# Second attention block of a fused cross-attention kernel: head outputs moved from SBUF to SBUF without a round through DRAM, and the first layer norm fed chunk by chunk

## The chip, the cores and the metric

The kernel runs on one core of one Trainium2 chip. The metric is the device time of one execution in microseconds; the median of three runs of the kernel before is given below. Lower is better. About 0.2% of the time (4.5 us) is what repeated runs of this kernel can tell from no change.

## The reference

Two layers run one behind the other on `x` [8, 100, 512] with a context `ctx` [8, 361, 512]. The first ("L0") is two cross-attentions with 16 heads of width 128 and one extra key and value per head, then an MLP. The second ("L1") is one masked cross-attention with 16 heads of width 32, then an MLP.

```python
# L0, for n in (1, 2):
h  = layer_norm(x, ln_n)
qh = (h @ wq_n + bq).reshape(b, q, 16, 128)
kh = concat(ctx @ wk_n + bk, bias_k);  vh = concat(ctx @ wv_n + bv, bias_v)
x  = x + softmax(qh @ kh.T / sqrt(128)) @ vh @ wo_n + bo
x  = x + gelu(layer_norm(x) @ w_fc1 + b_fc1) @ w_fc2 + b_fc2
# L1:
q, k, v = layer_norm(x) @ q_w + q_b, ctx @ k_w + k_b, ctx @ v_w + v_b   # 16 heads of 32
x = x + softmax(where(mask, q @ k.T / sqrt(32), -max)) @ v @ cproj_w + cproj_b
x = x + gelu_tanh(layer_norm(x) @ fc_w + fc_b) @ proj_w + proj_b
```

## The kernel before

It is written engine by engine, by hand: each engine has one in-order program, and semaphores join them. Activations lie transposed, 128 features on the partitions in 4 chunks (`c`) of 400 columns; 400 columns (`ROWS`) are the 4 batches x 100 rows of one half of the batch. Every product that needs it is made from a high and a low part, so each 128-deep step is three matmuls (`split_mms`, L872). ACT writes the high part (`high`, L1269), DVE the low part (`low` and `rest`, L1538 and L1542). SyncE (SP) issues every transfer, in the order of its program, and a wait in it holds all that stands behind. GpSimd (POOL) splits the weights (L791, L793) as they come through a stage of 3 tiles.

**The start.** `x` of the first half comes in one transfer of 800 KB. PE takes its mean (`first_mean`, L886), DVE centres it (`norm_centre`, L1568), ACT squares it (L1275), PE takes the variance (`first_var`, L892), ACT the root (`norm_std`, L1287), DVE the reciprocal (`norm_rstd`, L1584) and the scaled value (`norm_scale`, L1591), ACT and DVE the two parts of `hT`. Behind `first_var` PE makes the keys of heads 0 and 1 (12 matmuls each), then the queries of head 0, which wait for the whole norm. Then comes the loop over the units `n` (one head of one batch); unit `n` makes the keys of head `n`, the logits of `n-1` and the turned probabilities of `n-3`, and the queries of heads 1 to 3 lie between. All queries go through one PSUM bank, so each waits for DVE's low part of the one before.

**Block L1.** It runs in 34 steps `s` of 4 units `i` each (one unit is one head of one batch; a step is 4 heads of one batch, 4 steps are a batch). On PE step `s` holds: in each unit the turned probabilities (L1140, three units behind) and one matmul of logits (L1129); in units 0 and 1 the key projections of step `s+3` (6 matmuls each); in units 0 to 2 the sums over the values of step `s-2` (`pT,v`, 3 matmuls each); and in three steps of four, in units 2 and 3, one tile of the value projection (`w,ctxT`, 6 matmuls of 512 columns each). Steps 10 to 13 hold the queries of the second half too, and step 19 (`S_CPROJ`) the output projection of the first half (`project1(0, c)`), 12 matmuls in each unit.

The logits of a 32-wide head are one matmul over 96 rows (two parts and a cross part), so keys and queries are laid out anew by transfers. The keys go from `kT` to DRAM (`save_k`, L631) and come back in three transfers into `k3` (`load_k`, L641), which has two buffers: `load_k(s)` waits for the logits of step `s-2`. The 4 heads of a step leave PE as a tile `heads_out` (it is named `qs` in the rows), high part by ACT, low part by DVE (`y_lo`); it must come into `attnT` (the memory of `qT`) with each head in its own 100 columns. `save_heads` writes it to `y_parts` in DRAM (L646), `load_heads` reads it back in 4 transfers (L656). ACT may write the next `heads_out` only when `save_heads` has landed (`y_out`). For the second half `load_heads` waits until `project1(0, ...)` has read `attnT` (L653). In step `s` SP does, in this order:

```python
load_k(s + 1); save_heads(s - 3); save_k(s + 2)
...            # context, mask, queries of a batch, each in one step of four
load_heads(s - 3); load_jobs(...)     # weights
```

The last tile goes straight from SBUF to SBUF (`move_heads`, L664). `load_jobs` issues weight tiles up to a due time (`job_list`); its wait for POOL's split of the tile three places before is a wait of SP.

Of the kernel before, what the change touches and what calls it, by code (L numbers as in the profile page):

```python
# [12 lines left out]
ACT = mybir.ActivationFunctionType  # L13
# [4 lines left out]
P = 128  # L18
# [9 lines left out]
HG = 4  # L28
# [94 lines left out]
def job_list():  # L123
# [6 lines left out]
    for h in range(HG):  # L130
        add(-1, "k", 0, h)
        add(-1, "q", 0, h)
# [85 lines left out]
def build(nc, T, out):  # L218
# [8 lines left out]
    y_dram = nc.dram_tensor("y_parts", [NS, P, 2, ROWS], F32, kind="Internal").ap()  # L227
    q_dram = nc.dram_tensor("q_parts", [BATCH, P, 2, 4, LQ], F32, kind="Internal").ap()

    with ExitStack() as ctx:  # L230
# [60 lines left out]
        attnT, heads_out = qT, qs[1]  # L291
# [97 lines left out]
        S.y_out = sem("y_out")  # L389
# [13 lines left out]
        S.cN_lo = sem("cN_lo")  # L403
        S.x_in = [sem(f"x_in{k}") for k in range(2)]
# [94 lines left out]
        def norm_buffer(li):  # L499
            return 1 if li in (5, 9) else 0  # L500
# [11 lines left out]
        def hT_free(li):  # L512
# [3 lines left out]
            return {5: (S.s_mm, NU), 6: (S.up_mm, FF), 7: (S.q1_mm, 4), 8: (S.q1_mm, 8), 9: (S.c_mm, 2 * DC)}[li]  # L516
# [11 lines left out]
        def o_bank(G, c):  # L528
            return bank[O_LAST[c] if G == GN - 1 else M_BANK]

# [40 lines left out]
        def _(sp):  # L571
# [72 lines left out]
            def save_heads(t):  # L644
                sp.wait_ge(S.y_lo, t + 1)
                sp.dma_start(y_dram[t], f32(heads_out[:])).then_inc(S.y_out, 16)  # L646

            def load_heads(t):

                b, j = divmod(t, 4)  # L650
                sp.wait_ge(S.y_out, 16 * (t + 1))
                if b >= NB:
                    sp.wait_ge(S.c_mm, DC)  # L653
                for i in range(HG):
                    r, a = slice(i * HD1, (i + 1) * HD1), j * ROWS + b % NB * LQ
                    sp.dma_start(f32(attnT[r, :, a:a + LQ]), y_dram[t, r, :, i * LQ:(i + 1) * LQ]).then_inc(S.at_in, 16)  # L656

            def move_heads(t):

                b, j = divmod(t, 4)  # L660
                sp.wait_ge(S.y_lo, t + 1)
                for i in range(HG):
                    r, a = slice(i * HD1, (i + 1) * HD1), j * ROWS + b % NB * LQ
                    sp.dma_start(f32(attnT[r, :, a:a + LQ]), f32(heads_out[r, :, i * LQ:(i + 1) * LQ]))\  # L664
# [26 lines left out]
            sp.dma_start(xT[:, 0], T["x"][0]).then_inc(S.x_in[0], 16)  # L691
# [1270 lines left out]
```

## Time and profile before

| | us |
|---|---|
| median of 3 runs (2258.48 to 2263.29) | 2259.57 |
| the profiled execution | 2256.24 |
| its span (first to last instruction) | 2254.4 |
| PE busy | 2166.6 (96%) |
| DVE busy | 1571.2 (70%) |
| ACT busy | 1216.6 (54%) |
| POOL busy | 895.8 (40%) |
| block L1, from its first logits to the last value sums | about 1788 to 2101 |

The profiled execution took 1.8 us more than its span, and was 3.3 us under the median. Matmuls are pipelined and their ends are modelled, so short gaps can hide in a busy PE.

### The profile page before, as it was taken

How to read it: one execution, taken by the hardware profiler on the slowest of the kernel's cores; microseconds unless marked ns; L12 is line 12 of the kernel's file. 1: busy time of each engine (PE TensorE's matmuls, PEld its weight loads, DVE VectorE, ACT ScalarE, POOL GpSimd, SP SyncE). 2: the span in 40 equal slices, each digit the busy share in tenths (PEclk: the TensorE clock that was granted, in tenths of full speed). 3: DMA queues.
4: the chain of work that ended last, by engine and by line, in shares of the span. 5: the costliest groups of instructions: out<-in, count | busy, mean ns of one | idle time of the engine just before them, and what ended most of it. 6: DMA issues, size and time to landing. Idle time of an engine off the chain costs nothing.

```text
span 2254.4 us, 36915 instructions
## 1 busy us (share of the span) xinstructions
PE 2166.6 (96%) x12468; PEld 2099.9 (93%) x12468; DVE 1571.2 (70%) x3635; ACT 1216.6 (54%) x2900; POOL 895.8 (40%) x836
## 2 busy tenths in 40 slices
PE   7999999999999999999999999999999899888999
PEld 6999999999999999999999999998999888877999
DVE  6777688777778877776887777787455488668241
ACT  4555465555555555555555555555355476557343
POOL 4314444241444424134442423442577332231476
PEclk9999999999999999999999999999999999998999
DMA  4646454554645555464555546454443668665344
GB/s 137 137 90 136 102 126 102 109 136 85 149 97 120 102 121 127 82 151 101 113 103 125 122 86 148 104 111 81 114 146 108 175 187 222 183 173 167 101 121 115
DMA packets 162311, 282.68 MB, mean 125 GB/s; under 512 B 35408, under 2 KB 92880, under 8 KB 162128
## 3 DMA queue, kind: packets, MB, share of 16 engines
q1 hardware_dynamic: 162128, 280.32, 53.1%
q8 instruction: 105, 1.72, 0.3%
q14 instruction: 78, 0.64, 0.1%
HBM read 237.56 MB, written 29.47 MB: 118 GB/s over the span
## 4 chain that ended last, share of the span: by engine, by line
PE 79%; DMA 6%; POOL 4%; DVE 3%; SPq 3%; ACT 3%; issue 2%; ACTq 0%; POOLq 0%; DVEq 0%
PE bank L872 74%; DMA y_parts<-qs 3%; PE bank L960 3%; POOL mring L793 2%; SPq L656 2%; DMA ctxN_raw<-in_ctx 2%; SPq L641 1%; DVE ln_c L1591 1%; POOL mring L791 1%; DVE lnb L1584 1%; POOL ln_c L847 1%; PE bank L1140 0%; DMA stage<-in_fb 0%; ACT prob L1381 0%; DVE hT L1538 0%
## 5 line engine op out<-in xcount | busy, mean ns | idle before, releaser
L872 PE MATMUL bank<-ctxT,kring 128*128 128x362 f32 x3456 | 629.7, 330 | 1.1 <-DVE ctxT L1542 1.1
L872 PEld LDWEIGHTS bank<-ctxT,kring 128*128 128x128 f32 x3456 | 587.9, 190 | 3.3 <-issue 1.6
L791 POOL TENSOR_SCALAR mring<-stage 128x512 fp32r<-128x512 f32 x263 | 185.0, 704 | 864.5 <-PE bank L872 696.0
L793 POOL TENSOR_TENSOR mring<-stage,mring 128x512 fp32r<-128x512 f32 x325 | 447.0, 1376 | 110.7 <-ACT mring L1269 88.7
L872 PE MATMUL bank<-pT,ctxN 128*128 128x400 f32 (+1 forms) x2304 | 471.2, 352 | 0.2 <-DVE U L1542 0.2
L872 PEld LDWEIGHTS bank<-pT,ctxN 128*128 128x128 f32 (+1 forms) x2304 | 408.7, 189 | 1.7 <-issue 0.5
L872 PE MATMUL bank<-hT,mring 128*128 128x400 f32 x1608 | 322.1, 350 | 15.2 <-DVE hT L1538 9.0
L872 PEld LDWEIGHTS bank<-hT,mring 128*128 128x128 f32 x1608 | 296.6, 190 | 22.3 <-issue 13.2
L872 PE MATMUL bank<-U,mring 128*128 128x400 f32 x1536 | 303.2, 348 | 8.1 <-issue 6.3
L872 PEld LDWEIGHTS bank<-U,mring 128*128 128x128 f32 x1536 | 275.3, 188 | 10.3 <-issue 7.9
L1269 ACT ACTIVATE kT<-bank,cols 128x361 fp32r<-128x361 f32 (+1 forms) x288 | 160.7, 558 | 214.2 <-PE bank L872 214.2
L1542 DVE TENSOR_TENSOR ctxN<-ctxN_raw,ctxN 128x384 fp32r<-128x384 f32 x256 | 189.8, 745 | 78.6 <-ACT ctxN L1269 78.6
L1269 ACT ACTIVATE U<-bank 128x400 fp32r<-128x400 f32 x256 | 127.8, 499 | 147.1 <-PE bank L872 145.1
L1542 DVE TENSOR_TENSOR U<-bank,U 128x400 fp32r<-128x400 f32 x256 | 146.2, 571 | 76.1 <-ACT U L1269 75.0
L1620 DVE TENSOR_SCALAR_CACHE_REDUCE prob<-bank 100x362 f32<-100x362 f32 x256 | 135.2, 528 | 88.0 <-PE bank L872 88.0
L1317 ACT ACTIVATE prob<-prob,stat 100x362 f32<-100x362 f32 x256 | 151.2, 591 | 78.2 <-DVE prob L1620 78.2
L1269 ACT ACTIVATE pT<-bank 128x300 fp32r<-128x300 f32 x384 | 160.1, 417 | 57.6 <-PE bank L960 37.6
L1542 DVE TENSOR_TENSOR pT<-bank,pT 128x300 fp32r<-128x300 f32 x384 | 175.8, 458 | 9.1 <-ACT pT L1269 8.8
L1269 ACT ACTIVATE ctxN<-ctxN_raw 128x384 fp32r<-128x384 f32 x256 | 131.6, 516 | 82.3 <-DMA ctxN_raw<-in_ctx 82.3
L872 PE MATMUL bank<-kT,qT 128*100 128x362 f32 x768 | 169.2, 328 | 4.3 <-DVE kT L1538 4.2
L1538 DVE SCALAR_TENSOR_TENSOR kT<-bank,cols,kT 128x361 fp32r<-128x361 f32 (+1 forms) x288 | 168.3, 584 | 5.0 <-ACT kT L1269 5.0
L872 PE MATMUL bank<-part,mring 128*128 128x400 f32 x756 | 148.9, 346 | 7.9 <-POOL mring L793 7.4
(104 smaller groups left out, 2868.2 us busy)
## 6 DMA issues: line engine op xcount, KB each, us to landing
ctxT_raw<-in_ctx SPq DMA_DIRECT2D x72, 724.0 KB, 7.1
ctxN_raw<-in_ctx SPq DMA_DIRECT2D x256, 192.0 KB, 3.6
k<-k_parts SPq DMA_DIRECT2D x96, 181.0 KB, 3.4
stage<-in_wk SPq DMA_DIRECT2D x64, 256.0 KB, 4.4
stage<-in_wq SPq DMA_DIRECT2D x64, 256.0 KB, 4.1
stage<-in_wv SPq DMA_DIRECT2D x64, 256.0 KB, 4.0
stage<-in_wo SPq DMA_DIRECT2D x64, 256.0 KB, 2.7
stage<-in_fa SPq DMA_DIRECT2D x64, 256.0 KB, 2.6
```

The lines of the kernel that those rows point to most:

```text
L641: sp.dma_start(f32(k3[k * HD1:(k + 1) * HD1, s % 2]), k_dram[s, :, k_part].rearrange("(i r) n -> r i n", i=HG)).then_inc(S.k3_in[s % 2], 16)
L656: sp.dma_start(f32(attnT[r, :, a:a + LQ]), y_dram[t, r, :, i * LQ:(i + 1) * LQ]).then_inc(S.at_in, 16)
L791: nc.gpsimd.tensor_scalar(hi, src, 1.0, 1.0, ALU.mult, ALU.mult).then_inc(S.w_hi, 1)
L793: nc.gpsimd.tensor_tensor(lo, src, f32(hi), ALU.subtract).then_inc(S.w_ready, 1)
L847: nc.gpsimd.tensor_tensor(y, y, lnb[:, 1, :], ALU.mult).then_inc(S.ln_y, 1)
L872: mm = pe.matmul(dst, parts_l[a], parts_r[b], start=first and k == 0, stop=last and k == len(order) - 1)
L960: mm = pe.transpose(bank[T_BANK][:, t * LQ:(t + 1) * LQ], prob[0:LQ, n % PB, t * P:(t + 1) * P], ident[0:LQ, 0:LQ])
L1269: return nc.scalar.activation(dst, src, ACT.Identity, bias=bias)
L1317: nc.scalar.activation(x, x, ACT.Exp, scale=-1.0, bias=nmax[0:LQ, k:k + 1], accum_out=denom[0:LQ, k:k + 1]).then_inc(S.exp_ready, 1)
L1538: return nc.vector.scalar_tensor_tensor(out=dst, in0=src, scalar=bias, in1=f32(hi), op0=ALU.add, op1=ALU.subtract)
L1542: return nc.vector.tensor_tensor(dst, src, f32(hi), ALU.subtract)
L1620: nc.vector.tensor_scalar(prob[0:LQ, k, 0:LT], bank[2 + n % 2][0:LQ, 0:LT], -SCALE0, None, ALU.mult, ALU.min, accum_out=nmax[0:LQ, k:k + 1 ...
```

## The change

In block L1, `save_heads` and `load_heads` are gone with their DRAM buffer. `move_heads(s-2)` takes their place, at the end of SP's step instead of `save_heads(s-3)` and `load_heads(s-3)` in it. ACT's wait before the next `heads_out` is now for these four transfers. `attnT` becomes two tiles: the first half keeps the memory of `qT`, the second takes that of `hT`, so its moves wait for the last queries of step 13 and no longer for the output projection. The norms 8 and 9 change their buffers for it. The weights of the output projections and the first weights of the MLP get due times one step apart, where they were due together.

At the start, `x` comes in two transfers; ACT loads the tables of the square and of the root ahead of their use, by two operations on one column; the context is split before the squares; PE makes the keys of heads 0 to 3 ahead of the queries; these take the norm chunk by chunk, as DVE and ACT finish it, and go through different banks; `extra_k` and `extra_v` (six small DVE operations) come ahead of the reciprocal.

```diff
-    for h in range(HG):
-        add(-1, "k", 0, h)
-        add(-1, "q", 0, h)
+    for kind, h in (("k", 0), ("k", 1), ("q", 0), ("k", 2), ("k", 3), ("q", 1), ("q", 2), ("q", 3)):
+        add(-1, kind, 0, h)
...
-        add(T_ATT1 + 14, "1c", 0, j)
-        add(T_ATT1 + 30, "1c", 1, j)
+        add(T_ATT1 + 12 + j, "1c", 0, j)
+        add(T_ATT1 + 29 + j // 2, "1c", 1, j)
     F = NF
-    for t in (("a", F), ("a", F + 1), ("b", F), ("a", F + 2)):
-        add(T_ATT1 + 20, *t)
+    for k, t in enumerate((("a", F), ("a", F + 1), ("b", F), ("a", F + 2))):
+        add(T_ATT1 + 20 + k, *t)
...
-        attnT, heads_out = qT, qs[1]
+        attnT, heads_out = [qT, hT0], qs[1]
...
-            return 1 if li in (5, 9) else 0
+            return 1 if li in (5, 8) else 0
...
+            def move_heads(t):
+
+                b, j = divmod(t, 4)
                 sp.wait_ge(S.y_lo, t + 1)
-                sp.dma_start(y_dram[t], f32(heads_out[:])).then_inc(S.y_out, 16)
...
                 if b >= NB:
-                    sp.wait_ge(S.c_mm, DC)
+                    sp.wait_ge(S.q1_mm, 8)
                 for i in range(HG):
                     r, a = slice(i * HD1, (i + 1) * HD1), j * ROWS + b % NB * LQ
-                    sp.dma_start(f32(attnT[r, :, a:a + LQ]), y_dram[t, r, :, i * LQ:(i + 1) * LQ]).then_inc(S.at_in, 16)
+                    sp.dma_start(f32(attnT[b // NB][r, :, a:a + LQ]), f32(heads_out[r, :, i * LQ:(i + 1) * LQ]))\
                         .then_inc(S.at_in, 16)
...
-            sp.dma_start(xT[:, 0], T["x"][0]).then_inc(S.x_in[0], 16)
+            for k in range(2):
+                a = slice(2 * k * ROWS, (2 * k + 2) * ROWS)
+                sp.dma_start(xT[:, 0, a], T["x"][0, :, a]).then_inc(S.x0_in[k], 16)
...
-                if s >= BEHIND + 1:
-                    save_heads(s - BEHIND - 1)
...
-                if s >= BEHIND + 1:
-                    load_heads(s - BEHIND - 1)
                 load_jobs(jobs_due(T_ATT1 + s - 1) + STAGE)
-            move_heads(NS - 1)
+                if s >= BEHIND:
+                    move_heads(s - BEHIND)
...
-            keys(0)
-            keys(1)
+            for n in range(4):
+                keys(n)
             queries(0, 0)
...
                 if s:
-                    act.wait_ge(S.y_out, 16 * s)
+                    act.wait_ge(S.at_in, 64 * s)
...
             act.wait_ge(S.eps_ready, 1)
+            nc.scalar.activation(stat[:, 13:14], eps, ACT.Square).then_inc(S.table_a, 1)
+            context_high(0)
             norm_square(0)
-            context_high(0)
+            nc.scalar.activation(stat[:, 14:15], eps, ACT.Sqrt).then_inc(S.table_a, 1)
             norm_std(0)
             act.wait_ge(S.cols_in, 16)
-            norm_high(0)
+            key_high(0)
+            norm_high(0, (0,))
+            key_high(1)
+            norm_high(0, (1, 2, 3))
             query_high(0, 0)
```

The order on SP in block L1, steps 11 and 12 (`k_87` is `k3`, `qs_92` is `heads_out`, `qs_91` and `q_parts` belong to the queries of the second half). Before:

```order
L641 DMA k_87<-k_parts 32x4x362 x3
L646 DMA y_parts<-qs_92 128x800
L631 DMA k_parts<-kT 128x724
L614 DMA q_parts<-qs_91 128x4x100 x2
L625 DMA q_86<-q_parts 32x4x400 x3
L656 DMA qT<-y_parts 32x2x100 x4
L641 DMA k_87<-k_parts 32x4x362 x3
```

Now, the same place:

```order
L643 DMA k_87<-k_parts 32x4x362 x3
L633 DMA k_parts<-kT 128x724
L616 DMA q_parts<-qs_91 128x4x100 x2
L627 DMA q_86<-q_parts 32x4x400 x3
L654 DMA qT<-qs_92 32x2x100 x4
L643 DMA k_87<-k_parts 32x4x362 x3
```

The write to DRAM is gone, and the four transfers between two loads of keys come from SBUF; they carry the heads of one step later than those that they replace.

The order on DVE at the start, from its centred values to its first query. Before:

```order
L1568 TENSOR_TENSOR ln_c_76<-xT,bank 128x400 x4
L1542 TENSOR_TENSOR ctxT<-ctxT_raw,ctxT 128x724 x2
L1584 RECIPROCAL lnb<-lnb 128x200 x2
L1591 SCALAR_TENSOR_TENSOR ln_c_76<-ln_c_76,cols,lnb 128x400 x4
L1538 SCALAR_TENSOR_TENSOR hT<-ln_c_76,cols,hT 128x400 x4
L1769 CAST extra_k<-cols 128x16
```

Now, behind the six small operations on `extra_k` and `extra_v`:

```order
L1587 RECIPROCAL lnb<-lnb 128x200 x2
L1613 TENSOR_SCALAR kT<-extra_k 128x2
L1541 SCALAR_TENSOR_TENSOR kT<-bank,cols,kT 128x361
L1594 SCALAR_TENSOR_TENSOR ln_c_76<-ln_c_76,cols,lnb 128x400 x2
L1541 SCALAR_TENSOR_TENSOR hT<-ln_c_76,cols,hT 128x400
L1613 TENSOR_SCALAR kT<-extra_k 128x2
L1541 SCALAR_TENSOR_TENSOR kT<-bank,cols,kT 128x361
L1594 SCALAR_TENSOR_TENSOR ln_c_76<-ln_c_76,cols,lnb 128x400
L1541 SCALAR_TENSOR_TENSOR hT<-ln_c_76,cols,hT 128x400
L1594 SCALAR_TENSOR_TENSOR ln_c_76<-ln_c_76,cols,lnb 128x400
L1541 SCALAR_TENSOR_TENSOR hT<-ln_c_76,cols,hT 128x400 x2
```

The low parts of the first two keys now lie between the reciprocal and the chunks of the norm. On PE, 48 matmuls of keys stand between the variance and the first query, where 24 stood; the keys of heads 2 and 3 are gone from units 2 and 3.

## Rows read from the trace of the kernel before

**Rows 1.** Busy time by stretch: us, then by engine busy (x count), clock, DMA share, GB/s

```profile
core 0: us, PE busy (x) PEld busy (x) DVE busy (x) ACT busy (x) POOL busy (x), PEclk, DMA share, GB/s
1786.00:1908.00 122.00, 111.97 (x649) 98.57 (x648) 99.51 (x303) 87.20 (x228) 31.73 (x31) 0.97 0.74 205
1931.00:2064.00 133.00, 114.11 (x622) 99.22 (x621) 90.84 (x280) 78.41 (x206) 36.83 (x37) 0.94 0.62 177
2064.00:2097.00 33.00, 25.98 (x108) 20.80 (x106) 23.35 (x75) 20.28 (x56) 9.54 (x10) 0.69 0.48 138
```

**Rows 2.** The chain that ended last, at the start: start us, us, what

```profile
5.20 5.63 PE bank L886 x8
...
11.59 1.28 ACT L1275
...
13.47 4.66 PE bank L892 x8
...
18.15 0.61 ACT lnb L1287
...
18.79 2.67 DVE lnb L1584 x2
...
21.57 3.59 DVE ln_c L1591 x4
25.15 2.19 DVE hT L1538 x4
...
27.48 4.09 PE bank L872 x12
...
33.10 2.44 PE bank L872 x12
...
36.96 9.61 PE bank L872 x54
```

**Rows 3.** Timeline at the start, PE and DVE: start us, us, engine, line, operation

```profile
15.43 2.96 DVE L1542 TENSOR_TENSOR ctxT<-ctxT_raw,ctxT 128x724 fp32r<-128x724 f32 x2 [2.48 <-ACT ctxT L1269]
17.64 4.43 PE L872 MATMUL bank<-ctxT,kring 128*128 128x362 f32 x24
```

**Rows 4.** Busy time by stretch, during the first query (columns as in rows 1)

```profile
27.50:31.50 4.00, 4.00 (x12) 3.69 (x12) 0.57 (x5) 0.00 (x0) 0.00 (x0) 0.55 0.00 0
```

**Rows 5.** Timeline of SP's queue, one round of block L1

```profile
2030.12 1.47 SPq L641 DMA_DIRECT2D k<-k_parts  x3
2031.63 0.43 SPq L646 DMA_DIRECT2D y_parts<-qs  x1
...
2035.72 2.46 SPq L656 DMA_DIRECT2D qT<-y_parts  x4
2038.27 1.48 SPq L641 DMA_DIRECT2D k<-k_parts  x3
```

**Rows 6.** Waits of SP's queue, 1908 to 2064: us in total, times, longest

```profile
SPq L656 <- DMA y_parts<-qs: 38.3, 14, 4.5
SPq L653 <- PE bank L872: 13.4, 1, 13.4
```

**Rows 7.** Waits of PE, 1908 to 2064

```profile
PE bank L1129 <- DMA k<-k_parts: 7.7, 2, 5.3
...
PE bank L872 <- DMA qT<-y_parts: 2.1, 1, 2.1
```

**Rows 8.** Busy time by stretch, one step with a value tile, one without

```profile
2021.13:2029.27 8.14, 8.14 (x50) 7.24 (x50) 6.26 (x21) 6.55 (x17) 3.18 (x4) 1.00 0.59 173
2029.27:2035.69 6.42, 6.23 (x42) 5.46 (x41) 5.83 (x20) 4.63 (x12) 0.00 (x0) 1.00 0.73 212
```

**Rows 9.** Transfers by kind, 1780 to 2110: count, KB each, median us to landing

```profile
k<-k_parts SPq DMA_DIRECT2D x93, 181.0 KB, 3.4
y_parts<-qs SPq DMA_DIRECT2D x31, 400.0 KB, 4.2
...
qT<-qs SPq DMA_DIRECT2D x4, 25.0 KB, 1.9
```

**Rows 10.** Timeline of step 27: its last logits (PE), its head outputs (DVE)

```profile
2053.68 0.39 PE L1129 MATMUL bank<-k,q 96*100 96x362 f32 x1
...
2055.45 0.63 DVE L1538 SCALAR_TENSOR_TENSOR qs<-bank,cols,qs 128x400 fp32r<-128x400 f32 x1 [0.33 <-ACT qs L1269]
```

More of the change, by code:

```diff
@@ L403, in build @@
         S.cN_lo = sem("cN_lo")
+        S.x0_in = [sem(f"x0_in{k}") for k in range(2)]
+        S.table_a = sem("table_a")
         S.x_in = [sem(f"x_in{k}") for k in range(2)]
@@ L529, in o_bank, with q_bank @@
             return bank[O_LAST[c] if G == GN - 1 else M_BANK]
+        def q_bank(G, h):
+            return bank[(V_BANK[h] if G == 0 else M_BANK)][:, 0:ROWS]
         KEYS1 = [[0, 1], [2, 3], [], []]
@@ L912, in queries @@
                 if h == 0:
-                    if G % HG == 0:
+                    if G % HG == 0 and G:
                         norm_ready(G // HG)
@@ L918, in queries @@
                         pe.wait_ge(S.q_lo, HG)
-                else:
+                elif G:
                     pe.wait_ge(S.q_lo, HG * G + h)
+                elif h == 3:
+                    pe.wait_ge(S.q_lo, 1)
                 for c in range(DC):
-                    mm = split_mms(bank[M_BANK][:, 0:ROWS], w_cols(key, c), [hT_c(hT0, 0, c), hT_c(hT0, 1, c)],
+                    if G == 0 and h == 0:
+                        pe.wait_ge(S.ln_hi, c + 1)
+                        pe.wait_ge(S.ln_lo, c + 1)
+                    mm = split_mms(q_bank(G, h), w_cols(key, c), [hT_c(hT0, 0, c), hT_c(hT0, 1, c)],
                                    c == 0, c == DC - 1)
@@ L973, in value_sums @@
                     pe.wait_ge(S.u_lo, un - 1)
+                else:
+                    pe.wait_ge(S.q_lo, un + 2)
                 if G >= 1 and k < 2:
@@ L1173, in project1 @@
                     mm = split_mms(bank[CPROJ_BANK[half]][:, 0:ROWS], w_cols(("1c", half, j), c),
-                                   [attnT[:, p_, j * ROWS:(j + 1) * ROWS] for p_ in range(2)], j == 0, j == 3)
+                                   [attnT[half][:, p_, j * ROWS:(j + 1) * ROWS] for p_ in range(2)], j == 0, j == 3)
                 mm.then_inc(S.c_mm, 1)
@@ L1297, in query_high @@
                 act.wait_ge(S.q_mm, HG * G + h + 1)
-                high(qT[:, 0, h * ROWS:(h + 1) * ROWS], bank[M_BANK][:, 0:ROWS], head_col("bq", G, h))\
+                high(qT[:, 0, h * ROWS:(h + 1) * ROWS], q_bank(G, h), head_col("bq", G, h))\
                     .then_inc(S.q_hi, 1)
@@ L1302, in key_high @@
                 act.wait_ge(S.k_mm, n + 1)
+                if n in (2, 3):
+                    act.wait_ge(S.s_mm, n - 1)
                 high(kT[:, n % 2, 0, 1:LT], bank[n % 2][:, 1:LT], head_col("bk", n // 16, n % HG))\
@@ L1584, in norm_rstd, with norm_scale @@
                     nc.vector.reciprocal(lnb[:, 1, a], lnb[:, 0, a]).then_inc(S.ln_rstd, 1)
-            def norm_scale(li):
+            def norm_scale(li, chunks=range(DC)):
                 k = norm_buffer(li)
                 dve.wait_ge(S.ln_rstd, 2 * li + 2)
-                for c in range(DC):
+                for c in chunks:
                     y = ln_c[k][:, c, :]
@@ L1603, in query_low @@
                 a = slice(h * ROWS, (h + 1) * ROWS)
-                low(qT[:, 1, a], bank[M_BANK][:, 0:ROWS], head_col("bq", G, h), qT[:, 0, a]).then_inc(S.q_lo, 1)
+                low(qT[:, 1, a], q_bank(G, h), head_col("bq", G, h), qT[:, 0, a]).then_inc(S.q_lo, 1)
             def key_low(n):
@@ L1774, in _ @@
                                         cols[:, bv:bv + HEADS], ALU.subtract).then_inc(S.extra_ready, 1)
+            norm_rstd(0)
             dve.wait_ge(S.extra_ready, 4)
             dve.wait_ge(S.prob_cleared, 1)
+            key_low(0)
+            norm_scale(0, (0, 1))
+            norm_low(0, (0,))
+            key_low(1)
+            norm_scale(0, (2,))
+            norm_low(0, (1,))
+            norm_scale(0, (3,))
+            norm_low(0, (2, 3))
             query_low(0, 0)
@@ L1780, in _ @@
                     maximum(n - 1)
-                if n < NU:
+                if 2 <= n < NU:
                     key_low(n)
```

26 lines of the change are left out of this document (6 added, 20 removed).

## The prediction

> **What bounds the kernel now.** I read the busy times first, then the chain at the start, then SP's queue and its waits in block L1. PE is busy in 2166.6 of 2254.4 us, so a change pays only where PE stands still or runs at its lower clock. There are three such places in what the diff touches.
>
> At the start the chain goes hand over hand: mean on PE, table load and square on ACT, variance on PE, root on ACT, then 8.6 us on DVE (reciprocal, scale, low parts), then the first query on PE [rows 2]. PE makes two heads' keys beside it [rows 3], ends them at 22.07, and stands until 27.48. The first query then takes 4.09 us where the next takes 2.44: the granted clock was 0.55 in it [rows 2, 4], near 1.2 GHz, behind that pause.
>
> In block L1, from 1931 to 2064 PE was busy for 114.11 of 133 us at a mean clock of 0.94 [rows 1]. So 18.9 us are idle and 0.06 x 133 = 8.0 went by the lower clock. In 1786 to 1908 it is 10.0 and 3.7. SP's rounds tell why. One is: three loads of keys (1.47), the write of the heads (issued at 2031.63), a wait for its landing, four loads of heads (2.46 from 2035.72), the next keys at 2038.27: 8.15 us [rows 5]. SP stood 38.3 us in 14 such waits, and once 13.4 us until the projection of the first half had read `attnT` [rows 6]. A full step of PE is 8.14 us, one without a value tile 6.42 [rows 8]. So SP's round is as long as a full step, and whatever else SP must do (queries of a batch, weights that wait for POOL) makes it late: PE waited 7.7 us in two waits for keys and 2.1 for heads [rows 7]. Behind each the lower clock follows.
>
> **The change, part by part: the start.** The mean's 8 matmuls take 5.63 us [rows 2]. With `x` in halves the first can start before the second half is there. That gives nothing if both halves land together and half of 5.63, 2.8 us, at most; I take 1.1, since the two share the same transfer engines. The table of the square (1.28 us [rows 2]) is loaded ahead: 1.3 off the chain. That of the root lies beside the variance before and after: nothing. The split of the context by ACT (two operations) goes ahead of the squares; ACT had no work before 11.59, which covers it if the context has landed; if not, the squares wait and up to 2 us are lost. The variance so ends near 18.13 - 2.4 = 15.7, the reciprocal near 19.0. The six small DVE operations go into DVE's wait for the root, behind the 2.96 us of context [rows 3].
>
> From there DVE has the scale (3.59), the low parts (2.19) and two heads' key low parts, which I bound between 0.5 and 0.9 each by the low parts of `hT` (2.19 / 4) and of a scale operation (3.59 / 4): with two hand-overs to ACT about 7.8 us, so the last chunk is ready at 26.8. PE has 48 key matmuls, 2 x 4.43 = 8.9 us from 15.7 [rows 3], with waits for the low part of the first two to about 25.4; then three chunks of the query, and the fourth at 26.8. The first query ends near 27.4 where it ended at 31.57: 4.2 gained. The lower clock of that query is paid no more, that is inside the 4.2. Behind it, before, PE took 15.0 us to the turned probabilities at 46.57; this held the keys of heads 2 and 3 (4.4) and two waits for the shared bank (33.10 less 31.57 is 1.5, and 36.96 less 35.54 is 1.4). Without them it would be about 8 (the logits of head 0 lie in the second wait), but ACT and DVE have their own chain there, with the exponent's table; I take 9.7. **Start: 4.2 + 5.3 = 9.5 us less**, between 6 (nothing for the halves, the chain behind it slower) and 12. It lasts to the end only if what follows is paced by PE; it is, in rounds of dense matmuls.
>
> A rule speaks on the clock. By the rows, the query at clock 0.55 cost 4.09 - 2.44 = 1.65 us, and the 8.0 us above are of the same kind. The Trainium skill (TensorE: Matmul & The Clock Gate, Part 1: The HAM clock gate) would leave the ramp out of a model, as under 1% of a typical span. By that rule the sum would have no clock in it, and be some 5 us smaller; the sum goes by the rows.
>
> **The change: block L1.** What goes from SP's round: the write (0.43) and the wait for it (4.1 - 0.4). What stays is 1.47 + 0.43 + 2.46 = 4.4 us of 8.14, so SP is no longer the pace. The wait of 13.4 us goes, as the second half has its own tile. ACT's wait for the last heads goes too: the four moves land 1.9 us after issue [rows 9], well within a step. The four weights together are spread, so SP is not held by POOL for several tiles at once.
>
> What comes: the four moves wait for `y_lo` of PE's present step and stand ahead of the next load of keys. In step 27 the last logits end at 2054.07 and `y_lo` comes at 2056.08, 2.0 later [rows 10]. Before, SP could load keys as soon as the logits had ended; now 2.0 + 2.46 later, then 1.0 to the third issue and 3.4 to land [rows 9]: 8.9 us from the last logits to the first of the step after next. PE has between these one step and the rest of another, which holds six matmuls of 512 columns: 6 x 1.28 x 2.44 / 12 = 1.6 us by the second query [rows 2]. That is 9.7 where the next step is full, 6.42 + 1.6 = 8.0 where it is without values. So full steps are covered by 0.8 us, and each of the 7 steps without values waits about 0.9. That is the cover to watch. Landing is 3.4 in the median under a DMA share of 0.62 to 0.74 [rows 1]; one write of 400 KB per step less speaks for less.
>
> Sum for 1931 to 2064: the ceiling is 26.9. What stays is DVE's and ACT's own work for norm 8 in steps 22 to 28 (I keep 5) and three or four short steps that wait for keys (3 to 4): **18 us less**. For 1786 to 1908 there is up to 13.7 to win, but SP was not the pace in most of it and the three short steps there pay 0.9 each: 0, between -5 (slower) and +4. For 2064 to 2097 the idle 7.0 and the clock of 0.69 [rows 1] come from steps with little for PE, in which DVE and ACT are the pace (23.35 and 20.28 busy), and this stays; I take 2 for ACT's wait. Changed due times of weights, the buffers of norms 8 and 9: nothing, POOL has 36.83 busy of 133.
>
> Total 9.5 + 18 + 0 + 2 = 29.5. Against the profiled execution: 2256.2 - 29.5 = 2226.7; the median of the runs lay 3.3 higher, so **2230 us**.
>
> **Rivals.** (1) *Keys behind heads.* The queue waits for `y_lo` in every step, and if the keys then land later than 3.4 us, full steps wait too. The Trainium skill (DMA: Bandwidth & Descriptors, Anatomy of one DMA) says that a DMA engine waits for no semaphore and any wait is held by the issuing sequencer; the trace agrees, by the 13.4 us in which SP stood [rows 6]. At a landing of 4.5 to 5.1 each of some 28 steps loses 0.3 to 0.9, of which 15 us in the middle: total gain 14, 2246. For it: the waits of 5.3 and 2.4 for keys had landings above 4 behind a burst. Against: the burst is gone. This goes over to *slower*: 29.5 + 4.5 = 34 us must be lost over 28 steps, 1.2 us in each, so keys landing at 3.4 + 0.8 + 1.2 = 5.4 us in the mean. At 5.6 us (1.4 in each) the time would be 2230 + 39 = 2269. (2) *The start is taken back* by a later wait that does not move, such as a load of context: 9.5 less gain, 2239. Against it: SP's loads there wait for PE's progress, so they move with it. (3) *More is won*: the short steps run at 6.4, the clock stays up through steps 29 to 33, the first phase gives 4: 29.5 + 4 + 4 + 6 = 43, 2216. (4) *The keys are not first in effect*: the title says so, the queue has the moves of the step before ahead of them; this is rival 1 at its least and already in the sum.
>
> **How the numbers follow.** Forecast 0.58; rival 1 in its mild form 0.15, slower 0.04; rival 2 0.09; rival 3 0.14. The range goes from 2213 (rival 3 and the upper bound of the start) to 2247 (rival 1, mild). Faster by over 0.2% (4.5 us, what a measurement of this kernel can tell from no change) in all but the slower form: 0.94, the mild form of rival 1 reaching to no change with 0.02; slower 0.04.
>
> **What would show it.** In the profile after: `y_parts` gone; the first query ending near 27.4 and at full clock, the first turned probabilities near 37; PE busy over 90% from the first values' sums to step 28, with the clock near 1.0 where it was 0.94; no wait of 13.4 in SP, short ones for `y_lo` instead; steps of 8.1 to 8.4 and 7 to 7.8; block L1 about 20 us shorter in all. I am wrong if PE's waits for `k` add up to over 15 us (rival 1), or if PE's position near 400 us is less than 6 us earlier than before (rival 2).

## The result, and the profile after

| | before | after |
|---|---|---|
| median of 20 runs each, us | 2257.81 (2251.59 to 2264.06) | 2253.14 (2238.63 to 2259.55) |
| the profiled execution, us | 2256.24 | 2254.35 |
| its span, us | 2254.4 | 2252.6 |
| PE busy, us | 2166.6 | 2168.3 |
| written to HBM, MB | 29.47 | 16.78 |

The ratio, which is worked out over all runs and is not that of the two medians, is 0.9968, with a 95% interval of 0.9958 to 0.9978: the change is worth 0.32%, some 7 us (the medians differ by 4.7), where 28 were forecast, and 2253 lies above the range of 2213 to 2247. The sign is right, the size is off by a factor of four.

To see where the time is, I read the start of each step's first logits on PE's timeline, in both profiles. A step ends where the next begins.

| steps | before, us | after, us | difference |
|---|---|---|---|
| start of the program to step 0 | 1788.28 | 1785.57 | -2.7 |
| 0 to 13 | 121.97 | 127.95 | +6.0 |
| 14 and 15 | 16.28 | 24.60 | +8.3 |
| 16 to 23 | 94.60 | 76.10 | -18.5 |
| 24 to 30 | 58.40 | 63.17 | +4.8 |
| 31 to the end of the span | 174.9 | 175.2 | +0.3 |

So 18.5 us are won between steps 16 and 24, and 19 us are lost again in front of them and behind. A stretch of one profile is known to 2 or 3 us only: e_start below, whose block L1 is that of the kernel before, takes 2.0 us less in steps 0 to 13 and 3.1 less in steps 16 to 23. In the MLP ahead of step 0 about 2.5 us of the start's gain are gone in this pair of profiles (5.3 at 50 us, 5.0 at 1490, 2.7 at 1786): from 1560 to 1630 the granted clock was 0.95 where it was 0.98 before. That is a matter of the execution: kernels below with the same start reach step 0 anywhere from 1781.45 (e_queries) to 1785.37 (e_both) in their profiles.

PE's waits in block L1 (1783 to 2110; us in total, times, longest) answer to [rows 7]:

```profile
PE bank L1125 <- issue: 12.7, 6, 3.8
...
PE bank L1125 <- DMA k<-k_parts: 2.5, 4, 0.8
```

L1125 is the matmul of the logits. The waits for keys are 2.5 us in 4, all at steps behind one without a value tile: what I had called the cover to watch. The waits that matter bear no name ("issue"). But for 0.4 us at step 0 they lie at the first logits of steps 8, 12, 16, 24 and 28 (2.5, 0.7, 3.4, 1.8, 3.8 us, 12.3 in all), and each of these steps begins a new batch. The only thing those logits need that others don't is the load of the batch's queries (`load_q`, L627). Here is SP's queue ahead of step 16 (start us, us, engine, line, operation):

```profile
1926.05 3.09 SPq L654 DMA_DIRECT2D qT<-qs  x4
1929.23 1.48 SPq L643 DMA_DIRECT2D k<-k_parts  x3
1930.76 0.43 SPq L633 DMA_DIRECT2D k_parts<-kT  x1
1931.61 1.45 SPq L627 DMA_DIRECT2D q<-q_parts  x3
...
1934.19 2.51 SPq L654 DMA_DIRECT2D qT<-qs  x4
```

and PE's first logits of step 16, with its wait at the end:

```profile
1938.12 0.59 PE L1125 MATMUL bank<-k,q 96*100 96x362 f32 x1 [3.44 <-issue]
```

The queries are issued from 1931.61 to 1933.06, 5.3 us after step 15 began (1926.33), and step 16 starts 5.06 us behind the last of the three. Such a load lands 4.9 us after its issue in the median:

```profile
k<-k_parts SPq DMA_DIRECT2D x93, 181.0 KB, 3.3
...
q<-q_parts SPq DMA_DIRECT2D x19, 200.0 KB, 4.9
```

Before, SP issued the same loads at 1919.73, 1.3 us after step 15 had begun (1918.41). The move of the heads (L654) now stands at the end of SP's round and waits until PE's step is over:

```profile
SPq L654 <- DVE qs L1541: 131.9, 32, 8.9
```

and the load of the queries behind the next keys comes 4 us later in its step than it did. The writes of the second half's queries (L616) are hit as well, unevenly: they are issued 3.1, 1.2, 2.6 and 4.9 us into steps 11 to 14, where it was 1.3 in each. ACT waits for the third of them (issued at 1908.18) to land before it may write the next query's high part, and with it the probabilities, DVE and PE stand; step 14 has 12.81 us in place of 8.16:

```profile
1916.11 0.60 ACT L1265 ACTIVATE qs<-bank,cols 128x400 fp32r<-128x400 f32 x1 [2.54 <-DMA q_parts<-qs]
```

The late issue is 1.3 us of that wait. The write also took 7.4 us to land from the second of its two issues, where 5.0 is the median, and DVE then had two scalings of 1.90 and 1.10 us in place of 0.41 beside GpSimd's split of a context and of a weight. So the late write is a part of step 14's 4.7 us; no run takes it alone.

Behind the three longest of the waits for queries the clock is low: steps 8, 16 and 28 ran at a clock of 0.82, 0.85 and 0.76 and took 9.69, 9.44 and 10.36 us. Steps 12 and 24, behind 0.7 and 1.8 us, ran at 1.00. The windows of step 14, step 15 and step 16 of the changed kernel (columns as in rows 1):

```profile
1913.52:1926.33 12.81, 9.90 (x53) 8.72 (x51) 8.92 (x23) 6.16 (x17) 6.97 (x6) 0.87 0.67 175
1926.33:1938.12 11.79, 8.35 (x52) 7.49 (x51) 7.62 (x24) 6.62 (x17) 0.99 (x2) 0.98 0.71 175
1938.12:1947.56 9.44, 9.44 (x50) 8.55 (x50) 6.34 (x21) 5.88 (x15) 0.00 (x0) 0.85 0.42 124
```

Step 16 has no wait within it and takes 9.44 us at a clock of 0.85; in e_queries, e_moves, e_both and e_onetile below, where it stands behind no wait or one of at most 1.2 us, it takes 8.12 to 8.14.

**The start.** PE's timeline of the changed kernel:

```profile
10.69 2.95 PE L881 MATMUL bank<-ln_q,mean_w 128*128 128x400 f32 x8 [1.23 <-ACT ln_q L1271]
13.18 4.43 PE L861 MATMUL bank<-ctxT,kring 128*128 128x362 f32 x24
20.03 2.23 PE L861 MATMUL bank<-ctxT,kring 128*128 128x362 f32 x12 [2.42 <-DVE kT L1541]
24.60 2.24 PE L861 MATMUL bank<-ctxT,kring 128*128 128x362 f32 x12 [2.33 <-DVE kT L1541]
26.68 4.59 PE L861 MATMUL bank<-hT,mring 128*128 128x400 f32 x24
...
39.03 0.72 PE L861 MATMUL bank<-kT,qT 128*100 128x362 f32 x3 [2.17 <-DVE kT L1541]
39.58 0.48 PE L954 MATMUL bank<-ident,prob 100*128 100x100 f32 x3
39.78 3.78 PE L861 MATMUL bank<-ctxT,kring 128*128 128x362 f32 x12
```

The variance ended near 13.6 (forecast 15.7, before 18.13), but the first query near 29.0 (half of the 24 matmuls from 26.68; forecast 27.4, before 31.57). The turned probabilities came at 39.58 (forecast near 37, before 46.57), and the keys behind them at the lower clock (0.53 from 39.78 to 43.40), 3.78 us for what takes 2.2. From 50 us on the changed kernel is 5.0 to 5.5 us ahead. What took the rest is on DVE:

```profile
13.49 1.26 DVE L1768 CAST extra_k<-cols 128x16 fp32r<-128x16 f32 x1
14.79 0.54 DVE L1770 TENSOR_TENSOR extra_k<-cols,extra_k 128x16 fp32r<-128x16 f32 x1
15.26 0.16 DVE L1772 TENSOR_TENSOR extra_v<-cols 128x16 f32<-128x16 f32 x1
15.34 0.16 DVE L1768 CAST extra_k<-cols 128x16 fp32r<-128x16 f32 x1
15.54 1.17 DVE L1770 TENSOR_TENSOR extra_k<-cols,extra_k 128x16 fp32r<-128x16 f32 x1
16.64 0.16 DVE L1772 TENSOR_TENSOR extra_v<-cols 128x16 f32<-128x16 f32 x1
16.72 2.65 DVE L1587 RECIPROCAL lnb<-lnb 128x200 f32<-128x200 f32 x2
...
21.82 1.65 DVE L1541 SCALAR_TENSOR_TENSOR hT<-ln_c,cols,hT 128x400 fp32r<-128x400 f32 x1
...
25.66 0.62 DVE L1541 SCALAR_TENSOR_TENSOR hT<-ln_c,cols,hT 128x400 fp32r<-128x400 f32 x1
...
27.52 0.64 DVE L1541 SCALAR_TENSOR_TENSOR hT<-ln_c,cols,hT 128x400 fp32r<-128x400 f32 x1 [0.15 <-ACT hT L1265]
```

ACT's root was there at 14.3, the reciprocal starts at 16.72: the six small operations (0.16 to 0.18 each before) took 3.3 us. The stretched ones end where an operation of POOL ends:

```profile
12.90 1.83 POOL L782 TENSOR_TENSOR mring<-stage,mring 128x512 fp32r<-128x512 f32 x1
14.70 0.61 POOL L780 TENSOR_SCALAR kring<-stage 128x512 fp32r<-128x512 f32 x1
15.39 1.29 POOL L782 TENSOR_TENSOR kring<-stage,kring 128x512 fp32r<-128x512 f32 x1
```

12.90 + 1.83 = 14.73, and the first cast ends at 14.75; 14.70 + 0.61 = 15.31 and 15.33; 15.39 + 1.29 = 16.68 and 16.71. The Trainium skill (SBUF — State Buffer, SBUF: two separate sides) says that VectorE and GpSimd share one pair of ports and that whoever starts first holds it for its whole instruction, against VectorE's operations with two SBUF inputs or in a two-port mode. The trace agrees for the two additions (TENSOR_TENSOR `extra_k`), which have two SBUF inputs: their ends and GpSimd's fall together to 0.03 us. The cast has one input, and that it runs in a two-port mode is not shown here; its end fits as well.

### The profile page after: what moved, and what is told of

It is laid out like the page before. It is cut to its first block, busy times and chain, and to the rows that moved or that the text cites. A ratio compares the mean times of both kernels' runs of the same rounds, so it can differ in the third digit from the quotient of the medians.

```text
span 2252.6 us, 36889 instructions
## 1 busy us (share of the span) xinstructions
PE 2168.3 (96%) x12468; PEld 2105.5 (93%) x12468; DVE 1575.0 (70%) x3635; ACT 1219.2 (54%) x2902; POOL 897.3 (40%) x836
## 3 DMA queue, kind: packets, MB, share of 16 engines
HBM read 234.39 MB, written 16.78 MB: 112 GB/s over the span
## 4 chain that ended last, share of the span: by engine, by line
PE 83%; DVE 5%; POOL 3%; ACT 3%; DMA 2%; issue 2%; SPq 1%; ACTq 0%; POOLq 0%; DVEq 0%
PE bank L861 78%; PE bank L954 3%; POOL mring L782 2%; DMA ctxN_raw<-in_ctx 1%; PE bank L1136 1%; DVE ln_c L1594 1%; PE bank L1125 1%; POOL mring L780 1%; DVE lnb L1587 1%; DMA q_parts<-qs 1%; ACT prob L1379 1%; POOL ln_c L836 1%; DMA k<-k_parts 1%; DVE prob L1709 1%; SPq L654 0%
## 5 line engine op out<-in xcount | busy, mean ns | idle before, releaser
L861 PEld LDWEIGHTS bank<-hT,mring 128*128 128x128 f32 x1608 | 295.9, 190 | 13.6 <-POOL mring L782 6.5
```

The lines of the kernel that those rows point to most:

```text
L861: mm = pe.matmul(dst, parts_l[a], parts_r[b], start=first and k == 0, stop=last and k == len(order) - 1)
```

## The experiments

The theory at this point: the 19 us lost are the queries of a batch (and the writes of the second half's queries) issued behind the wait for the heads, and the start's missing 4 us are DVE's operations beside POOL. The rival of the prediction is that the keys behind the heads cost the time. Each ratio below is against runs of the kernel before on the same chip, taken beside it.

### The two halves of the change: e_start and e_block

e_start is the kernel before with every hunk of the diff that touches the start, e_block with all the others.

```diff
 # e_start
+            for n in range(4):
+                keys(n)
 # e_block
+                if s >= BEHIND:
+                    move_heads(s - BEHIND)
```

> The kernel before with the part of the change at the start alone: x in halves, the two tables, keys of four heads first, own banks for the first queries, the norm chunk by chunk. Theory (the trace of the changed kernel has the first logits of all later units 5.0 to 5.5 us earlier): 5 us less than before, ratio 0.9978. The prediction on record had 9.5 us less (0.9958). Rival (the start is given back later, so that only the marks up to 1500 us move): ratio 0.9990 to 1.0000.

Measured: 2252.42, ratio 0.9980 (0.9968 to 0.9992), 4.5 us less.

> The kernel before with the part of the change in block L1 alone: heads moved from SBUF to SBUF, two tiles for the heads, weights' due times spread, norms' buffers swapped. Theory (the block gains 18 us between steps 16 and 24 and loses as much in front of it and behind it, because the queries of a batch and the writes of the second half's queries stand behind the wait for the heads): 0 to 3 us less, ratio 0.9987 to 1.0003. The prediction on record had 20 us less (0.991).

Measured: 2256.07, ratio 0.9992 (0.9980 to 1.0004), no change that can be told. The two multiply to 0.9972, and the whole change had 0.9968: no sign that the halves act on each other, and both fall short of what I had put down for them (9.5 and 20 us). In e_block's profile the waits are the same ones: 11.7 us in 5 at the logits without a name, 125.7 us of SP for the heads.

### The queries of a batch: e_queries

```diff
-                if s % 4 == 3 and s // 4 + 1 in range(2, BATCH):
+                if s % 4 == 2 and s // 4 + 1 in range(2, BATCH):
                     load_q(s // 4 + 1)
```

> The changed kernel with the load of a batch's queries issued one step earlier (s % 4 == 2 in place of 3), nothing else. Theory (PE waits at the first logits of a batch for these queries, 12.7 us in 6 waits, and the lower clock follows): 10 to 15 us less than the changed kernel, so near 2240, ratio to before 0.991 to 0.993, and the five waits at the first logits of a batch gone but for the one at the first step. Rival (the keys behind the heads are the cost): no change against the changed kernel, 0.9968, and the waits turn up as waits for keys.

Measured: 2236.13, ratio 0.9906 (0.9893 to 0.9920). That is 17 us less than the changed kernel by the medians and 14 by the ratios. The one moved line gives more than the whole change did. PE's waits in block L1:

```profile
PE bank L1125 <- DMA k<-k_parts: 2.9, 5, 1.0
...
PE bank L1125 <- issue: 0.4, 1, 0.4
```

The nameless waits are gone (12.7 to 0.4), those for keys stay (2.5 to 2.9). So the queries were the cause, and the keys behind the heads were not. At 14 to 17 us the gain is at the upper end of the 10 to 15 expected or above it. The waits were 12.3 of it, and the clock behind them comes back too: steps 8, 16 and 28 take 8.13, 8.13 and 8.75 us in place of 9.69, 9.44 and 10.36, 4.5 us more. Step 14 is no shorter here (14.69 us): in it SP now waits for the late write of the queries to land, 3.8 us, before it may load them.

### The wait for the heads, moved behind the keys: e_moves, e_both

```diff
                     load_k(s + 1)
+                if s >= BEHIND + 1:
+                    move_heads(s - BEHIND - 1)
...
-                if s >= BEHIND:
-                    move_heads(s - BEHIND)
```

> The changed kernel with each step's four moves of heads placed one step later, directly behind the next load of keys, so that no load of keys or queries and no write of queries stands behind the wait for the heads (y_lo) of PE's present step. Theory: SP's long waits for y_lo (131.9 us in 32) gone, the write of the second half's queries no longer late (ACT's 2.5 us wait and step 14 of 12.8 us back to about 8.2), the queries of a batch issued 5 us after the step begins: 10 to 18 us less than the changed kernel, 2235 to 2243, ratio to before 0.990 to 0.993. Rival (the moves now land so late that ACT waits to write the next heads): ACT's waits for the moves grow by over 5 us and the ratio stays at 0.996 or above.

Measured: 2235.39, ratio 0.9901 (0.9886 to 0.9917), 18 us less than the changed kernel by the medians and 15 by the ratios. SP's waits in block L1 (1782 to 2105):

```profile
SPq L639 <- PE bank L1126: 87.9, 30, 8.1
...
SPq L654 <- DVE qs L1542: 21.7, 16, 5.0
```

The wait for the heads fell from 131.9 to 21.7 us, not to nothing as I had written; SP now stands mostly for PE's logits of the step before (L639), and no wait of PE for keys is left in the list. Step 14 fell to 10.13 us and step 15 to 9.58, not to the 8.2 expected: the writes of the queries stand behind the moves here too (the third is issued 2.8 us into step 13, 2.6 in the changed kernel, 1.3 before), and ACT waits 5.7 us in two for them. ACT waits once for a move, 2.9 us, where it was 3.2 in the changed kernel: the rival falls.

e_both has this and e_queries' edit.

> The changed kernel with both edits: moves of heads behind the next load of keys, and the load of a batch's queries one step earlier. Theory (the two edits remove the same waits, PE's for a batch's queries; what is left with the moves edit alone is 2.8 us in 4 waits at the first logits of a batch): 2 to 4 us less than with the moves edit alone (2235.4), so 2231 to 2234, ratio to before 0.988 to 0.9895. Rival (the two remove different costs and add up): 0.984.

Measured: 2231.84, ratio 0.9897 (0.9877 to 0.9917). By the medians 3.5 us under e_moves, by the ratios, each against runs of the kernel before on its own chip, 1 us; that it is better than e_moves is not shown, that the two edits do not add up is.

### What the 18 us between steps 16 and 24 were: e_tiles, e_onetile

e_tiles gives the kernel before the two tiles for the heads (and the swap of norm buffers that goes with them), and keeps the way through DRAM. e_onetile takes the second tile away from e_moves.

```diff
 # e_tiles, on the kernel before
-        attnT, heads_out = qT, qs[1]
+        attnT, heads_out = [qT, hT0], qs[1]
...
-                    sp.wait_ge(S.c_mm, DC)
+                    sp.wait_ge(S.q1_mm, 8)
 # e_onetile, on e_moves
-                    sp.wait_ge(S.q1_mm, 8)
+                    sp.wait_ge(S.c_mm, DC)
```

> The kernel before with two tiles for the heads of the two halves (and the buffers of norms 8 and 9 swapped, which that needs), all else as before: SP's one wait of 13.4 us for the projection of the first half goes, the way through y_parts stays. Theory: half or more of the 18 us that the change won between steps 16 and 24 came from this wait; 6 to 12 us less than before, ratio 0.9947 to 0.9973. Rival (the gain came from the shorter round of SP in every step): 0.999 to 1.000.

Measured: 2251.72, ratio 0.9987 (0.9974 to 0.9999): 3 us, by the interval between 0.2 and 6, half of the least I expected, though SP's 13.4 us wait of [rows 6] is gone.

> The changed kernel with the moves edit, but one tile for the heads of both halves as before (norms' buffers as before too): the moves of the second half wait for the projection of the first. Theory (with two tiles alone the kernel before won 3 us, so the wait matters little there, but now ScalarE's next heads and the keys stand behind it): 3 to 8 us slower than the moves edit with two tiles (2235.4), one SP wait of 12 us or more at the projection. Rival (the wait is covered in both): within 2 us of 2235.4.

Measured: 2245.77, ratio 0.9945 (0.9928 to 0.9962), 10 us slower than e_moves, where 3 to 8 were expected. SP's wait for the projection, and ACT's for the moves behind it:

```profile
SPq L651 <- PE bank L862: 17.0, 1, 17.0
```

```profile
ACT qs L1266 <- DMA qT<-qs: 12.9, 2, 10.2
```

The lengths of the steps in the profiles say the same (us, read as above). Each column is one run, and for e_onetile, e_moves and e_queries it is the fastest of theirs, 7, 5 and 4 us under the median:

| step | before | after | e_tiles | e_onetile | e_queries | e_moves |
|---|---|---|---|---|---|---|
| 14 | 8.16 | 12.81 | 8.14 | 9.83 | 14.69 | 10.13 |
| 15 | 8.12 | 11.79 | 8.17 | 9.31 | 8.11 | 9.58 |
| 16 | 10.74 | 9.44 | 11.18 | 8.12 | 8.13 | 8.13 |
| 19 | 20.69 | 16.89 | 21.32 | 25.34 | 16.89 | 16.90 |
| 22 | 15.05 | 8.16 | 12.70 | 8.26 | 9.36 | 8.26 |
| 23 | 13.30 | 10.65 | 12.63 | 9.85 | 8.14 | 9.07 |
| 27 | 9.07 | 12.82 | 8.99 | 9.96 | 9.06 | 9.97 |
| 0 to 30 | 291.3 | 291.8 | 285.3 | 281.1 | 274.9 | 271.9 |

Steps 22 and 23 took 28.35 us before and 18.81 after, 9.5 less. e_onetile, with the direct moves and one tile, has all of that, and e_tiles, with two tiles and the way through DRAM, 3.0 of it. But e_onetile has one thing more that e_tiles lacks, the weights' due times one step apart, and this is a rival for the same 9.5 us that no run takes away. In the kernel before, the keys of step 23, for which PE waited 5.3 us [rows 7], were issued behind four tiles of weights, in which SP waited 4.5 us for POOL:

```profile
1996.04 0.58 SPq L578 DMA_DIRECT2D stage<-in_fa  x1
1996.67 5.75 SPq L578 DMA_DIRECT2D stage<-in_1c  x3
2002.52 1.33 SPq L641 DMA_DIRECT2D k<-k_parts  x3
```

The wait at step 23 is in e_tiles (4.2 us) and e_start (5.4) too, which have the old due times; in the kernels with the new ones it is 1.0 us at most (e_queries). What the direct moves took away for certain is ACT's wait before it may write the next heads: 23.6 us in 8 waits before and 20.0 in 5 in e_tiles, 3.2 in one in the changed kernel. How the 9.5 us divide between the two is not shown.

Step 19, the projection, needs both: with one tile and direct moves it is the longest of all, since ACT may write new heads only when the old ones have been moved. The second tile is worth 3 us behind the DRAM path, hardly clear of noise, and 10 behind the direct one: a wait's length in a queue (13.4 us) was no measure of either.

### The start: s_hold, s_cols

Both stand on e_moves and ran once each, so that their times (2235.65 and 2231.89) decide nothing; their marks are read from that one profile.

```diff
 # s_hold, in POOL's splits
+                if key == ("q", 0, 1):
+                    pool.wait_ge(S.ln_lo, DC)
 # s_cols, on SP directly behind x, and on DVE the six operations ahead of norm_centre(0)
+            sp.dma_start(cols[:], T["cols"]).then_inc(S.cols_in, 16)
             load_jobs(1)
             load_ctxT(0)
```

> The changed kernel with the moves edit, and GpSimd's splits of the queries' weights of heads 1 to 3 held until the low parts of the first norm are written. Theory (operations of VectorE are stretched while GpSimd runs: 1.65 us for a low part of 0.62, 2.09 for two scales of 0.62, 1.36 for one): from the reciprocal on they take 0.6 each, the last low part of hT ends 1.5 to 2.5 us earlier than 28.2 us. Rival (they wait for ScalarE's high parts): no change there. Either way the later marks move by less, since the held splits then run beside the next steps.

DVE's timeline in e_moves, from the scale on, with POOL busy:

```profile
19.87 2.09 DVE L1595 SCALAR_TENSOR_TENSOR ln_c<-ln_c,cols,lnb 128x400 f32<-128x400 f32 x2
21.89 1.64 DVE L1542 SCALAR_TENSOR_TENSOR hT<-ln_c,cols,hT 128x400 fp32r<-128x400 f32 x1
...
24.44 1.36 DVE L1595 SCALAR_TENSOR_TENSOR ln_c<-ln_c,cols,lnb 128x400 f32<-128x400 f32 x1
...
27.59 0.63 DVE L1542 SCALAR_TENSOR_TENSOR hT<-ln_c,cols,hT 128x400 fp32r<-128x400 f32 x1
```

and in s_hold, in which POOL did nothing from 19.5 to 25.5:

```profile
19.93 1.17 DVE L1597 SCALAR_TENSOR_TENSOR ln_c<-ln_c,cols,lnb 128x400 f32<-128x400 f32 x2
21.25 0.64 DVE L1544 SCALAR_TENSOR_TENSOR hT<-ln_c,cols,hT 128x400 fp32r<-128x400 f32 x1 [0.15 <-ACT hT L1268]
...
22.37 0.62 DVE L1597 SCALAR_TENSOR_TENSOR ln_c<-ln_c,cols,lnb 128x400 f32<-128x400 f32 x1
...
24.79 0.64 DVE L1544 SCALAR_TENSOR_TENSOR hT<-ln_c,cols,hT 128x400 fp32r<-128x400 f32 x1 [0.16 <-ACT hT L1268]
```

The last low part ends at 25.43 in place of 28.22, 2.8 us earlier (1.5 to 2.5 expected), from the same start. ACT's high parts wait for DVE, not the other way: the rival falls. The first turned probabilities come at 38.41 in place of 41.10.

> The changed kernel with the moves edit, the columns of biases loaded directly behind x, and VectorE's six small operations on them ahead of the first centring, where it waits for PE. Theory (these six took 3.3 us on VectorE's path to the reciprocal, where they ended 2.5 us after the root was there): the reciprocal starts at 14.2 to 15 in place of 16.8, the last low part of hT ends near 26, the marks behind it move by 1.5 to 2.5 us. Rival: PE's keys bound the first query, and it moves by less than 0.5.

The six operations took 0.17 to 0.18 us each at 5.4, in front of POOL's first split (6.99). The reciprocal starts at 14.41 (expected 14.2 to 15), the first turned probabilities come at 39.26, 1.8 us earlier. The last low part however ends at 27.48 and not near 26: POOL runs beside it here too, and its first low part still takes 1.64 us, as in e_moves.

### Versions that beat both kernels: f_best, f_warm, f_order

f_best is e_both with s_hold and s_cols and one edit more:

```diff
 # DVE, and the same on ACT with key_high
-                if 2 <= n < NU:
+                if 4 <= n < NU:
                     key_low(n)
...
+                if n in (1, 2):
+                    key_low(n + 1)
 # f_warm, on f_best
+            for k in range(6):
+                pe.matmul(bank[0][:, 0:P], mean_w[:], mean_w[:], start=True, stop=True)
             first_mean()
+            for k in range(5):
+                pe.matmul(bank[0][:, 0:P], mean_w[:], mean_w[:], start=True, stop=True)
             first_var()
 # f_order, on f_warm
-            context_high(0)
             norm_square(0)
+            context_high(0)
```

> The changed kernel with all that helped, and one edit more: moves behind the next keys, queries of a batch one step earlier, GpSimd's splits for heads 1 to 3 held until the first norm's low parts, columns first and VectorE's six small operations on them ahead of the centring, and the high and low parts of the keys of heads 2 and 3 written one unit earlier (PE waited 2.1 to 2.4 us for VectorE's kT at the logits of head 2). Theory: the start's gains add up, since they lie on one chain: first turned probabilities at 35 to 36.5 us in place of 41.1, the kernel 5 us under the one with the two edits of block L1 (2231.8): 2226 to 2228, ratio to before 0.9865 to 0.9880. Rival (the start's gains are given back by what is late next, the held splits): 2230 to 2232.

Measured: 2231.39, ratio 0.9877 (0.9859 to 0.9895). The turned probabilities come at 36.45, as expected, 4.65 us ahead of e_moves. One load of context far behind is issued at 1290.04 us against 1295.35 in e_both, so the start's gain lasts to there. The median lies where the rival had it (2230 to 2232), the ratio where the theory had it (0.9865 to 0.9880), and against e_both's 0.9897 the intervals overlap: the start's further gain shows in the marks, not in the times.

> The same with 6 small matmuls of mean_w by itself ahead of the mean and 5 between mean and variance, whose results nothing reads. Theory (the mean ran at the lower clock, 4.4 to 5.3 us, and the variance in some profiles took 4.65 in place of 2.95): mean 2.7 to 3.2, variance 2.95 or less, 2 to 4 us off the marks behind. Rival (the mean waits for the second half of x, or the small matmuls delay it): no change.

Measured: 2229.47, ratio 0.9882 (0.9864 to 0.9900). The mean took 3.15 us in place of 4.50 and the variance began at 10.72 against 10.52, 4.65 us long in both: no mark moved, the rival holds. What bounds the variance by this trace is ACT, which waited until 8.74 for the context, split it, and only then took the squares.

> The kernel with the small matmuls, and ScalarE's squares of the first norm put ahead of its split of the first context. The small matmuls took the mean from 4.5 to 3.15 us, yet the variance began at the same 10.7 us, because ScalarE waited until 8.7 for the context and split it (1.5) before the squares. Theory: squares from 7.4, variance from 9.0 to 9.5 in place of 10.7, the first turned probabilities 1 to 1.5 us earlier (35.2 to 35.7); ratio to before 0.0005 lower than the 0.988 of the two kernels before it, which lies inside their intervals. Rival (the keys, which need the context, are now the bound and start later than 14.9): no mark moves earlier.

Measured: 2226.85, ratio 0.9862 (0.9846 to 0.9879). The variance began at 9.83, the keys 1.0 us earlier than in f_warm, and yet the turned probabilities came at 36.80 (36.65 in f_warm). So the theory fell for the marks. DVE's last low part of `hT` ended no earlier either (24.80, 24.63 in f_warm), which points to DVE as the bound there; no run tests that. This is the lowest median of the study, 1.4% under the kernel before; that it differs from f_best and f_warm is not shown. In its profile the small matmuls did not help the mean, which took 4.38 us with the same instructions ahead of it that gave 3.15 in f_warm.

## Why the prediction was wrong

**Block L1, the step that failed.** Under "What comes" I costed the wait for `y_lo` for the keys alone. That costing was right: full steps are covered, steps behind one without values wait a little (2.5 us in all where 6 were allowed). But the same sentence held for everything that SP issues in a round, and the queries of a batch stand behind the keys there, with 4.9 us to land against 3.3. They had been issued 1.3 us into the step and were now at 5.3. I had named them ("whatever else SP must do") as something that makes SP late, and not asked what makes them late. What was lost outside steps 16 to 23 is 6.0 + 8.3 + 4.8 = 19 us in one profile, with the writes of the second half's queries and the noise of single stretches in it. Taking the wait off the queries gave back 14 (ratios) to 17 us (medians) in e_queries, and waiting for the heads of the step before instead, in e_moves, 15 to 18.

**1786 to 1908: 0, and 1908 to 1931: not looked at.** Steps 0 to 13 lost 6.0 us, just past the bound of 5 (steps 7 and 8, at a load of queries, have 4.6 of it); the 8.3 us of steps 14 and 15 lay between two of my windows, in a stretch where the kernel before was running at its full pace. A stretch with nothing to win is where a change can only lose, and it had no term.

**1931 to 2064: 18.** This window holds most of step 16 and steps 17 to 28. Steps 16 to 28 took 13.65 us less, not 18: steps 16 to 23 gave 18.5, and steps 24 to 28 lost 4.85 again; 3.75 of that is step 27, whose end waits for the last batch's queries (3.8 us), and 1.6 step 28 behind it. So here too it was the queries that were missing from the sum, and the 18.5 next to a forecast of 18 is chance. The reasons were in part right: ACT's waits for the way through DRAM went, and steps 22 and 23 gave 9.5 us. The spread due times of the weights, which I had put at nothing, may have a share in these. The 13.4 us wait, taken away alone, gave 3 us.

**2064 to 2097: 2.** Steps 29 and 30 took 14.97 us before and 14.89 after, and from step 31 to the end 0.3 us were lost: nothing, where I had 2 for ACT's wait.

**The start: 9.5.** It gave 5.3 in the profile, 4.5 by e_start. "The six small DVE operations go into DVE's wait for the root" was the wrong step: they ended 2.4 us after the root was there. The bounds for DVE's operations, 3.59 / 4 for a scale and 2.19 / 4 for a low part, took durations from a stretch in which POOL was partly idle; the chain from the reciprocal's end to the last low part took 8.8 us where I had 7.8. The table load, the halves of `x` and the variance went better than forecast by 2.1 us. Behind the query I had 9.7 us to the turned probabilities, and it was 10.6, then 1.6 more by the lower clock.

**The rivals.** Rival 1 had the right mechanism, a queue held by `y_lo`, with the wrong victim: its test was the landing of the keys, which stayed at 3.3. Rival 2 had a later wait take the start back; half of it was never won, and what was won lasted. Of the two signs of being wrong that I named, PE's waits for `k` of over 15 us did not come (2.5), and a gain of less than 6 us near 400 us did (5.5).

## What to carry to other kernels

When a wait is put into a queue that works in order, list every transfer that is issued behind it in a round, including those issued once in four rounds, and compare for each the time from its new issue to its first use with its landing time; here the rare one, the queries, was the one that came too late. Two changes that land in one version, here the direct moves and the due times, need a run that has one without the other. A load whose buffer has long been free belongs as early as its buffer allows. And an operation that is moved onto a path must be costed with the engines that will be busy beside it there, not with its duration where it stood.

## What the runs showed of the hardware

- VectorE's operations with two SBUF inputs, and its casts of 128x16, took up to 1.26 us in place of 0.16 beside GpSimd, three of them ending with a GpSimd operation to 0.03 us; the low parts from PSUM kept their 0.58 us beside the same load. Block L1 shows it too: in step 14 of the changed kernel a scaling of 100x361 that takes 0.41 us took 1.90, beside a split of the context by GpSimd of 1.71.
- The granted clock differs between executions of one program, and the time with it: of the changed kernel's 20 runs the shortest (2238.63) had a mean clock of 0.992, the longest (2259.55) 0.983. A profile's total is therefore one draw: e_block's was 2250.64 against a median of 2256.07. The Trainium skill (TensorE: Matmul & The Clock Gate, Part 1: The HAM clock gate) warns that the ramp varies from run to run; the runs agree, with 3.15 and 4.38 us for the same eight matmuls of the mean behind the same small ones. That section would also leave the ramp out of a model, as under 1% of a typical span. As a share of the whole that holds here: the 4.5 us that steps 8, 16 and 28 won back with the clock are 0.2% of the time. But the whole change is worth 5 to 7 us, so a forecast of it cannot leave them out.
- A head's move of 25 KB within SBUF lands 1.9 us after its issue in the median (2.2 to 2.4 in e_both), against 4.2 us for the write to DRAM and 2.2 for the read back, and the four take SP 2.5 us to issue either way.
